# Whole fp32 taps for two of three convolution tiles, and row scales split between GpSimd and VectorE

### What is the reference?

```python
# x: (8, 192, 48, 48); layer 0, D_INNER = 384, D_STATE = 16, L = 2304
xin, z = split(einsum('bhwc,oc->bhwo', x_hwc, in_proj_w))         # fp32
conv = depthwise 3x3 convolution of xin (384 channels, padding SAME) + conv_b
u = silu(conv)
dt_low, B, C = split(u @ x_proj_w.T)
delta = softplus(dt_low @ dt_proj_w.T + dt_proj_b)
h_t = exp(delta_t * A) * h_(t-1) + delta_t * u_t * B_t            # 16 states a channel
y_t = sum over states (h_t * C_t) + u_t * D_param
out = (y - mean) * rsqrt(var + 1e-5) * ln_g + ln_b                # over 384 channels
out = (out * silu(z)) @ out_proj_w, then fuse_w, instance norm, + x
# layer 1: layer norm, window product with sedenion weights, gelu, projection, MLP
```

### What does the change do?

For tiles 1 and 2, from the chunk after the first on, ScalarE writes the input whole, as fp32, and TensorE multiplies it with whole fp32 taps: 9 matmuls instead of 27, in pieces of 4, 4 and 1 taps (tile 1) and 1, 4 and 4 (tile 2). VectorE builds the two whole diagonal matrices once, in the first chunk, and no longer makes the low parts of these tiles. The copy of tile 1 out of PSUM moves from step 2 to step 3. Of the row scales of the layer norm VectorE adds the epsilon and makes the shift, and GpSimd makes the power alone.

```diff
--- before.py
+++ after.py
@@ -119,7 +119,7 @@
     ident, fst, sgn = shared.ident, shared.fst, shared.sgn
-    when = {"X": (-2, NS - 3), "A": (-1, NS - 2), "U": (0, NS - 2), "S": (0, NS - 1), "O": (1, NS), "P": (2, NS + 1)}
+    when = {"F": (-2, -2), "X": (-2, NS - 3), "A": (-1, NS - 2), "U": (0, NS - 2), "S": (0, NS - 1), "O": (1, NS), "P": (2, NS + 1)}
     ctx = ExitStack()
@@ -152,12 +152,17 @@
-        xin = [sb("xin_high", ROOM, F32R),
+        xin_whole, xin_high = ctx.enter_context(in_two_types(nc, "xin_high", ROOM))
+        xin = [xin_high,
                shared.weights_r[:, EARLY:EARLY + np.prod(ROOM[1:])].rearrange("p (m r w) -> p m r w", m=ND, r=ROWS + 2)]
...
         xin_flat = [part.rearrange("p m r w -> p m (r w)") for part in (xin[0][:], xin[1])]
...
+        whole_flat = xin_whole[:].rearrange("p m r w -> p m (r w)")
+        diag_whole = shared.weights[:, EARLY // 2:EARLY].rearrange("p (m t c) -> p m t c", m=ND, t=9)
         pre, u = sb("pre", [P, ND, TC]), sb("u", [P, ND, TC])
...
...
@@ -240,7 +246,7 @@
         xin_set = count("xin_set", [(f"{m}", "X", 1) for m in range(ND)])
-        xlow_set = count("xlow_set", [(f"{m}", "X", 1) for m in range(ND)])
+        xlow_set = count("xlow_set", [("0", "X", 1), ("1", "F", 1), ("2", "F", 1)])
         pre_set = count("pre_set", [(f"{m}", "A", 1) for m in range(ND)])
@@ -253,17 +259,22 @@
         mv_set = count("mv_set", [("x", "O", 1)])
-        veps_set, rstd_set = count("veps_set", [("x", "O", 2)]), count("rstd_set", [("x", "O", 1)])
+        veps_set, rstd_set = count("veps_set", [("x", "O", 1)]), count("rstd_set", [("x", "O", 1)])
         shift_set = count("shift_set", [("x", "O", 1)])
...
-        def readers(name):
+        def in_parts(n, m):
...
+            return m == 0 or n.off == -2
+        def readers(n, name):
             what, i = name.rstrip("012"), name[-1]
-            return {"xin": [(xlow_set, i)], "conv": [(pre_set, i)], "xp": [(low_low, "x")],
+            return {"xin": [(xlow_set if in_parts(n, int(i) if i.isdigit() else 0) else xin_set, i)], "conv": [(pre_set, i)], "xp": [(low_low, "x")],
                     "back": [(affined, i)], "dt": [(dt_set, i)], "out": [(fz_set, i)],
...
@@ -390,7 +401,17 @@
                     pe.wait_ge(xin_set.sem, xin_set.after(n if m == 0 else n.shift(-1), f"{m}"))
-                    pe.wait_ge(xlow_set.sem, xlow_set.after(n if m == 0 else n.shift(-1), f"{m}"))
+                    if in_parts(n if m == 0 else n.shift(-1), m):
+                        pe.wait_ge(xlow_set.sem, xlow_set.after(n if m == 0 else n.shift(-1), f"{m}"))
+                    elif n.off == 0:
+                        pe.wait_ge(whole_set, m)
+                if not in_parts(n if m == 0 else n.shift(-1), m):
+                    for tap in range(first, end):
+                        last = nc.tensor.matmul(o[:, 0:RUN], diag_whole[:, m, tap, :], whole_flat[:, m, bass.ds(tap // 3 * WIDE + tap % 3, RUN)],
+                                                start=(tap == 0), stop=(tap == 8))
+                    if end == 9:
+                        last.then_inc(filled.sem, 1)
+                    return
@@ -482,7 +503,7 @@
                         pe.wait_ge(mergedone, ND)
-                        pe.wait_ge(xlow_set.sem, xlow_set.after(n.shift(-1), "2"))
+                        pe.wait_ge(xin_set.sem, xin_set.after(n.shift(-1), "2"))
                 else:
...
@@ -515,10 +537,14 @@
                         warm_up(7 if s == 2 else 1, win_a)
-                    if A and s < 2:
+                    if A and n.off < 0 and s < 2:
                         conv(n, 1, CONV1[s], CONV1[s + 1])
-                    if A and 2 <= s < 5:
+                    if A and n.off < 0 and 2 <= s < 5:
                         conv(n, 2, CONV2[s - 2], CONV2[s - 1])
+                    if A and n.off >= 0 and s < 3:
+                        conv(n, 1, WHOLE1[s], WHOLE1[s + 1])
+                    if A and n.off >= 0 and 2 <= s < 5:
+                        conv(n, 2, WHOLE2[s - 2], WHOLE2[s - 1])
                     if S and s == 5:
@@ -588,14 +614,14 @@
                 o = filled_by(n, f"xin{m}")
-                nc.scalar.activation(xin[0][:, m, :, 1:SIDE + 1], o[:, 0:TH].rearrange("p (r w) -> p r w", w=SIDE),
+                nc.scalar.activation((xin_high if in_parts(n, m) else xin_whole)[:, m, :, 1:SIDE + 1], o[:, 0:TH].rearrange("p (r w) -> p r w", w=SIDE),
                                      ACT.Copy).then_inc(xin_set.sem, 1)
...
                 for j in range(ND):
-                    nc.scalar.activation(yt[:, j, :], yt[:, j, :], ACT.Identity, bias=rstd[:, 3, j:j + 1],
+                    nc.scalar.activation(yt[:, j, :], yt[:, j, :], ACT.Identity, bias=rstd[:, 2, j:j + 1],
                                          scale=rstd[:, 1, j:j + 1]).then_inc(normed.sem, 1)
@@ -702,8 +728,8 @@
                     take_out(n.shift(-1), 1)
-                if A and s in (0, 2, 5):
-                    m = (0, 2, 5).index(s)
+                if A and s in (0, 3, 5):
+                    m = (0, 3, 5).index(s)
                     take_conv(n, m)
@@ -818,17 +844,11 @@
-            def row_scales(n):
...
-                pool.wait_ge(mv_set.sem, mv_set.after(n, "x"))
-                nc.gpsimd.tensor_scalar(rstd[:, 0, :], mv[:, :, 1], EPS, 1.0, ALU.add, ALU.mult).then_inc(veps_set.sem, 1)
-                nc.gpsimd.tensor_scalar(rstd[:, 2, :], mv[:, :, 0], -1.0, 1.0, ALU.mult, ALU.mult).then_inc(veps_set.sem, 1)
+            def deviations(n):
                 pool.wait_ge(veps_set.sem, veps_set.after(n, "x"))
                 nc.gpsimd.tensor_tensor(rstd[:, 1, :], rstd[:, 0, :], mhalf[:], ALU.pow).then_inc(rstd_set.sem, 1)
-                pool.wait_ge(rstd_set.sem, rstd_set.after(n, "x"))
-                nc.gpsimd.tensor_tensor(rstd[:, 3, :], rstd[:, 1, :], rstd[:, 2, :], ALU.mult).then_inc(shift_set.sem, 1)
@@ -852,7 +872,7 @@
                     if O and s == 7:
-                        row_scales(n)
+                        deviations(n)
                     if O and s == 14 and n.off < NS:
@@ -921,6 +941,14 @@
             nc.vector.tensor_scalar(aneg[:], aneg[:], -1.0, None, ALU.mult).then_inc(aneg_set, 1)
+            def whole_taps(n, m):
+                dve.wait_ge(filled.sem, filled.after(n, f"conv{m}"))
+                for border in (0, SIDE + 1):
+                    nc.vector.memset(xin_whole[:, m, :, border:border + 1], 0.0)
+                nc.vector.tensor_tensor(diag_whole[:, m], ident[:].unsqueeze(1).broadcast_to([P, 9, P]),
+                                        cw[:, m].unsqueeze(2).broadcast_to([P, 9, P]), ALU.mult).then_inc(whole_set, 1)
@@ -1009,15 +1037,17 @@
                         nc.vector.tensor_tensor(du[:], delta[:, nxt], u[:], ALU.mult).then_inc(du_set.sem, 1)
-                    if X and n.off >= 0 and s in (9, 13, 14):
-                        x_low(n, (9, 13, 14).index(s))
-                    if n.off == -1 and s in (13, 14):
-                        x_low(n, s - 13)
+                    if X and n.off >= 0 and s == 9:
+                        x_low(n, 0)
+                    if n.off == -1 and s == 13:
+                        x_low(n, 0)
                     if S:
...
                             scale(n, s - 1)
+                    if n.off == -1 and s in (2, 5):
+                        whole_taps(n, 1 if s == 2 else 2)
                     if A and s == (7 if n.off < 0 else 8):
@@ -1037,14 +1067,17 @@
                         last.then_inc(mv_set.sem, 1)
+                        dve.wait_ge(mv_set.sem, mv_set.after(n, "x"))
+                        nc.vector.tensor_scalar(rstd[:, 0, :], mv[:, :, 1], EPS, None, ALU.add).then_inc(veps_set.sem, 1)
                     if S:
                         scan(n, s, ND - 1)
+                    if O and s == 7:
+                        dve.wait_ge(rstd_set.sem, rstd_set.after(n, "x"))
+                        nc.vector.scalar_tensor_tensor(rstd[:, 2, :], mv[:, :, 0], -1.0, rstd[:, 1, :], ALU.mult, ALU.mult).then_inc(shift_set.sem, 1)
                     if n.off == NS and s == 8:
...
                         first_inputs(n, nxt)
-                    if n.off == 0 and s == 1:
-                        x_low(At(-1), ND - 1)
                     if n.off == -1 and s == 7:
```

More of the change, by code:

```diff
@@ L183, in layer0 @@
         st6, mv = sb("st6", [P, ND, 6]), sb("mv", [P, ND, 2])
-        rstd = sb("rstd", [P, 4, ND])
+        rstd = sb("rstd", [P, 3, ND])
         og = sb("og", [P, ND, TC])
@@ L204, in layer0 @@
         bordered, diag_set, low_ready, half_set = sem("bordered"), sem("diag_set"), sem("low_ready"), sem("half_set")
+        whole_set = sem("whole_set")
         merged, mergedone, alogged, aneg_set, cut = sem("merged"), sem("mergedone"), sem("alogged"), sem("aneg_set"), sem("cut")
@@ L368, in use @@
                 earlier = before_it(n, name)
-                for c, event in readers(earlier[1]) if earlier else []:
```

(2 more changed lines are left out.)

### What does the profiler show before the change?

How to read it: one execution, slowest core, us unless ns; L and a number is a source line. 1 busy time by engine, 2 the same in 40 slices (tenths; PEclk the granted TensorE clock), 3 DMA queues, 4 the chain that set the end, 5 groups by cost and what they waited for, 6 DMA issues and landing times. The chain is left out here.

```text
span 744.7 us, 10801 instructions; the slowest of 8 cores (733.1 to 744.7 us)
## 1 busy us (share of the span) xinstructions
PE 635.8 (85%) x3872; PEld 533.1 (72%) x3872; DVE 520.6 (70%) x826; ACT 389.6 (52%) x761; POOL 412.0 (55%) x287
## 2 busy tenths in 40 slices
PE   8978879779967978896675678779999999999998
PEld 5767458457845865593455565569999999999997
DVE  6189899999999999998799995386233333342434
ACT  2367665786687778666855754345133123132243
POOL 1069879889987999898699893385000000000000
PEclk9999899999999999999867678889999999999999
DMA  8144323322332333247523310300000000000000
GB/s 173 12 126 111 96 90 111 87 91 85 108 94 88 95 103 92 72 116 184 152 77 112 88 43 1 95 1 1 2 13 1 13 13 1 13 14 1 13 1 25
DMA packets 38693, 48.67 MB, mean 65 GB/s; under 512 B 7152, under 2 KB 37872, under 8 KB 38384
## 3 DMA queue, kind: packets, MB, share of 16 engines
q1 hardware_dynamic: 35520, 44.36, 21.8%
q10 hardware_dynamic: 3120, 3.62, 1.7%
HBM read 45.90 MB, written 2.06 MB: 64 GB/s over the span
## 5 line engine op out<-in xcount | busy, mean ns | idle before, releaser
L867 POOL TENSOR_TENSOR drive<-du,brow 128x1152 f32<-128x1152 f32 x95 | 252.1, 2655 | 38.8 <-DVE du L960 38.8
L949 DVE TENSOR_TENSOR_SCAN hst<-far,carry,drive 128x384 f32<-128x384 f32 x160 | 155.2, 1001 | 7.2 <-ACT far L686 7.1
L686 ACT ACTIVATE far<-delta,aneg 128x384 f32<-128x384 f32 x192 | 110.7, 585 | 70.8 <-DVE hst L949 63.1
L472 PE MATMUL gather<-ident,prod 128*128 128x128 f32 x864 | 125.1, 296 | 21.8 <-ACT gather L686 21.4
L472 PEld LDWEIGHTS gather<-ident,prod 128*128 128x128 f32 x864 | 111.2, 154 | 31.5 <-issue 28.3
L1347 PE MATMUL wps<-xm,weights 128*128 128x144 f32 x768 | 129.1, 291 | 1.0 <-POOL tpm L1275 0.8
L842 POOL TENSOR_TENSOR prod<-hst,crow 128x384 f32<-128x384 f32 x96 | 98.2, 1023 | 41.1 <-DVE hst L949 23.9
L1251 POOL TENSOR_SCALAR trs<-tmv 96x3 f32<-96x3 f32 x16 | 4.0, 253 | 205.7 <-DVE tmv L1561 205.1
L1347 PEld LDWEIGHTS wps<-xm,weights 128*128 128x128 f32 x768 | 108.0, 192 | 3.8 <-POOL tpm L1275 1.7
L467 PE MATMUL cps<-low,pick_r 128*128 128x384 f32 x96 | 48.1, 501 | 56.4 <-DVE prod L939 51.8
L939 DVE TENSOR_TENSOR prod<-hst,cps 128x768 f32<-128x768 f32 x96 | 89.1, 928 | 3.0 <-DVE hst L949 3.0
(11 more groups left out here) (212 smaller groups left out, 1143.3 us busy)
## 6 DMA issues: line engine op xcount, KB each, us to landing
brow<-rows_dram SPq DMA_DIRECT2D x96, 192.0 KB, 3.0
crow<-crows_dram SPq DMA_DIRECT2D x96, 192.0 KB, 3.2
out_dram<-x_a SPq DMA_DIRECT2D x8, 144.0 KB, 1.8
weights<-wmm_dram ACTq DMA_DIRECT2D x1, 1024.0 KB, 8.8
weights<-wkt_dram ACTq DMA_DIRECT2D x1, 1024.0 KB, 11.7
x_a<-x_dram SPq DMA_DIRECT2D x1, 936.0 KB, 8.1
out_dram<-x_b SPq DMA_DIRECT2D x8, 72.0 KB, 2.0
weights<-wmt_dram ACTq DMA_DIRECT2D x1, 512.0 KB, 13.4
```

The costliest lines, as they stand in the source:

```text
L472: return nc.tensor.matmul(gather_flat[:, bass.ts(b, P)], src[:, b % ND, bass.ts(b // ND, P)], ident[:], is_transpose=True, start=(s == "ud ...
L686: nc.scalar.activation(decay[m], delta[:, par, m, :], ACT.Exp, scale=aneg[:, m, s:s + 1]).then_inc(decayed.sem, 1)
L867: nc.gpsimd.tensor_tensor(drive[:, t % RING], du[:], brow[:, t % RING, :].unsqueeze(1).broadcast_to([P, ND, TC]), ALU.mult).then_inc(drive ...
L949: nc.vector.tensor_tensor_scan(hst[:, s % RING, m, :], decay[m], drive[:, s % RING, m, :], carry[:, s, m:m + 1] if n.off else 0.0, ALU.mul ...
```

### How long did it take before?

| | |
|---|---|
| time, median of 3 runs | 750.06 us (749.51 to 750.12) |
| the profiled execution | 746.56 us, span of its slowest core 744.7 us |
| spans of the eight cores | 733.1 to 744.7 us |
| busy, share of the span | PE 85%, DVE 70%, POOL 55%, ACT 52% |
| the stretch 192 to 258 us | DVE 63.05, POOL 59.70, PE 54.19, ACT 47.78 us busy of 66; granted TensorE clock 0.97 |
| the stretch 324 to 390 us | DVE 57.04, POOL 55.77, PE 47.65, ACT 43.42 us busy of 66; granted TensorE clock 0.82 |

### Faster or slower?

Run time stayed within half a per cent, up by 0.41%.

The changed kernel took 753.22 us against 749.83 us for the kernel before, medians of 20 runs each; the ratio is 1.0041 with a 95% interval of 1.0027 to 1.0054. It is slower by 3.4 us. The profiled execution of the changed kernel took 748.88 us with a span of 747.1 us on its slowest core. The rows are of core 7, the slowest in both traces; chunks are counted from 0, and the rows around 270 us are of chunk 3.

The account below looks back on a forecast made before the run. VectorE was taken to set the pace while the chunks are scanned. 5.5 us lost behind tile 2 less 2.9 us gained gave about 2.5 us, 2 us of it kept: 752 us, range 746.5 to 756.

Parts of the forecast that it names:

- The main cause: Step 4: four fp32 taps, 2.6 us, stand where seven parts, 1.3 us, stood; the second tile ends about 1.6 us later.
- an fp32 tap costs more than its three parts: TensorE's convolution: nine whole fp32 taps at about 0.65 us, 5.8 us, against 27 parts at 0.18 us, 4.9 us.
- The loss behind tile 2: From step 4, through ScalarE's fixed queue to the decay VectorE awaits: 1.1 us lost per chunk, 5.5 us over 5 chunks.
- The gain: Two input-tile splits taken off VectorE per chunk: 0.72 us a chunk, 2.9 us over 4 chunks.
- the first subtraction: First split of an input tile taken off VectorE in a chunk: 0.57 us a step forward in the timeline.
- the second: Second split taken off VectorE: only 0.15 us of its 0.57 us counted, as VectorE already waits 0.74 us for TensorE.
- The two small operations on VectorE: Two added operations on 3 numbers a row, claimed to fall beside waits that exist anyway.
- The strongest way to the other side: fp32 taps no slower than parts, or TensorE's fuller queue keeps its clock up: 745 us; chance of faster 0.32.
- the sum: Whole kernel: 5.5 us lost, 2.9 us gained, about 2.5 us slower, of which 2 us kept.

### Why was the prediction right in direction and short in size?

The prediction was 752 us, slower by 2 us, and the measured time is 753.2 us, slower by 3.4 us. The main cause is the one it named: in step 4 of each chunk TensorE now runs four fp32 taps, about 2.6 us, where seven reduced-precision parts, about 1.3 us, ran before. The second convolution tile ends later, ScalarE waits 1.07 us for it, its fixed queue of silus and table loads moves back, and VectorE waits 1.36 instead of 0.41 us for the decay behind that queue. With two of the four taps of that step left out, and nothing else changed, that wait fell to 0.21 us and the kernel took 748.9 us instead of 753.2 us.

- That an fp32 tap costs more than its three parts: it was put at 0.65 us against 0.54 us, and the trace of the changed kernel gives 0.66 us, 3.7 times the 0.18 us of a part. The Trainium skill, "FP8 and Floating Point Precision", section "TensorE Precision Notes", says that true fp32 makes four passes through the array; the trace is in line with it if a part makes one pass.
- The loss behind tile 2 was put at 1.1 us a chunk. From the layer norm's statistics in step 6 to the second scan of step 8 the traces show 1.15 us in chunk 3, but 2.3 us in chunk 1 and 1.5 us in chunk 2. This is the term that was too small. In chunk 1, 1.16 us of the 2.3 us lie before the scan that waits for ScalarE, as counted, and 1.14 us are the x projection behind it on TensorE, which took 3.88 us instead of 2.74 us. In that stretch TensorE idles 4.0 us instead of 2.9 us, and its clock stays at the lower level of 1.2 GHz for longer (granted clock 0.50 from 140 to 146 us; before 0.61 from 140 to 142.5 us and 0.71 from 142.5 to 145 us). The excess shrinks and turns round over the chunks: the projection took 3.88, 3.18, 2.85 and 2.67 us in chunks 1 to 4, in the kernel before 2.74, 2.98, 3.21 and 3.48 us.
- That does not make the clock the cause. The kernel before loses more to the half clock than the changed one: with four added matmuls in that idle time it took 744.6 us instead of 749.9 us, the changed kernel with five took 751.1 us instead of 753.2 us, and the x projection took 2.15 us in both. With this idle time filled in both, the change costs 6.5 us. So the half clock hides a part of the loss and decides how much of it shows; why it falls at another point of each chunk no run isolated.
- The gain was put at 0.72 us a chunk, 0.57 us for the first subtraction and 0.15 us for the second, 2.9 us in all. With the two subtractions left out and the convolution still in parts, the kernel before gained 3.2 us by the medians, but only 1.0 us over three chunks of its trace, as its x projection became longer by up to 1.1 us. In the changed kernel the same stretch won 0.55 us a chunk: the two subtractions less what the longer pieces in steps 0 and 1 cost (VectorE's wait for TensorE in step 3 grew from 0.74 to 1.12 us).
- The two small operations on VectorE were said to fall beside waits that exist anyway. The first does, in 0.17 us. The second was mis-sized: it took 1.00 us for three numbers a row. As there was a wait of 1.18 us for TensorE behind it, it was covered all the same; the row scales split in this way on the kernel before left the time at 750.2 us, ratio 1.0000 (0.9987 to 1.0013). In the last chunk with scans, where no such wait follows, the same stretch takes 8.3 us instead of 7.1 us; and with TensorE's idle time filled, where the wait is gone too, the operation costs about 0.95 us in every chunk. So it was free by luck, as the half-clocked projection happened to cover it.
- The strongest way to the other side, fp32 taps no slower than their parts or a steadier clock, did not come about.
- That 752 us lies so near to 753.2 us is partly luck. Net, the sum loses 0.38 us in each of chunks 1 to 4 (1.1 us less 0.72 us), 1.1 us in three chunks; the traces show 2.8 us in three chunks (204.6 to 207.4 us). And the time is that of the slowest core, which hangs in part on the end of chunk 4, a stretch that the prediction does not treat apart: there one transfer that ScalarE issues itself holds it for 2.4 to 5.8 us in both kernels (0.3 us in chunk 3), and from step 6 of chunk 4 to step 6 of chunk 5 it takes 69 to 76 us, by core, in one execution of the kernel before.

Not settled: the whole taps without the split of the row scales took 755.75 us, more than the full change. Its trace shows one more stretch at half clock, in step 13 of chunk 3 on all eight cores, worth 2.05 us (70.64 against 68.59 us for that chunk), after TensorE had idled 2.18 us instead of 1.80 us. That GpSimd's shorter work in the full change prevents this is a guess: VectorE waited 0.57 us instead of 0.19 us for GpSimd just before, but no run isolated it. And the two intervals (1.0049 to 1.0091 and 1.0027 to 1.0054) overlap.

### What carries over to other kernels?

Count work moved to another engine at the step where that engine's result is awaited, not over the stage: the change added about 1 us of TensorE time a tile, and what hurt most was the 1.3 us in the one piece that ends a tile for which a queue on a third engine stands ready. When fewer and longer instructions replace many short ones, the pieces may have to be cut anew by their time, the last one first; that is advice from these rows, and no run here tried another cut. And when a result moves with the granted clock, run the old kernel with the same idle time filled before the clock is blamed; here that kernel gained 5.3 us, more than the 3.4 us that the change cost. And where the metric is the slowest of eight cores, look at how far the cores differ in each stretch before a difference of 2 us in one trace is explained.

### What did the runs show of the hardware?

The small operation on VectorE that makes the shift waits for GpSimd. Its rows and those of GpSimd's `drive` in the changed kernel, once with GpSimd at work and once with GpSimd idle:

```profile
282.67 1.00 DVE L1076 SCALAR_TENSOR_TENSOR rstd<-mv,rstd 128x3 f32<-128x3 f32 x1
...
354.21 0.14 DVE L1076 SCALAR_TENSOR_TENSOR rstd<-mv,rstd 128x3 f32<-128x3 f32 x1
```

```profile
281.02 2.62 POOL L887 TENSOR_TENSOR drive<-du,brow 128x1152 f32<-128x1152 f32 x1
...
349.63 2.62 POOL L887 TENSOR_TENSOR drive<-du,brow 128x1152 f32<-128x1152 f32 x1
354.38 1.02 POOL L862 TENSOR_TENSOR prod<-hst,crow 128x384 f32<-128x384 f32 x1 [2.13 <-DVE hst L977]
```

It ends at 283.67 us, 0.03 us after GpSimd's instruction (281.02 + 2.62 = 283.64 us); with GpSimd idle it takes 0.14 us. The same holds in chunk 1, where it ends at 145.05 us and GpSimd's at 145.03 us. The Trainium skill, "SBUF — State Buffer", section "SBUF: two separate sides", says that a VectorE operation with two SBUF inputs and a GpSimd operation that reads SBUF take a shared port pair as an exclusive lock, for a whole instruction, and that the other one is blocked. The trace agrees: this operation reads `mv` and `rstd`, GpSimd's reads `du` and `brow`, all in SBUF. The busy row hides it: a wait for the port counts as duration, not as idle time.

TensorE's clock fell around its idle times in step 6, 2.9 us in the kernel before and 4.0 us in the changed one: at clock 0.50 a gather of nine transposes took 2.15 us instead of 1.15 us, and four to five matmuls put into the idle time brought the x projection behind it from 2.7 to 3.9 us down to 2.15 us. In the kernel before that was worth 5.3 us of 750 us, though VectorE and not TensorE sets the pace.

An issue of a transfer can hold the engine that makes it: while the DMA engines were 95% busy, one held ScalarE for 5.84 us that took 0.31 us in the chunk before. That their load was the reason is likely, but no run isolated it.
